# Decoder stack with routed experts: the place of one dense expert, the bias products, the mixes and the stores in the order of steps

**Profiler page.** The page is one execution under the profiler, slowest core; times in us unless marked ns, Lnnn a source line. Parts: engine busy times, 40 slices in busy tenths (PEclk is TensorE's granted clock), DMA queues, the critical chain, the costliest instruction groups (busy, mean ns, idle before and its releaser), DMA issues. The chain is left out here.

```text
span 575.7 us, 18798 instructions; the slowest of 8 cores (572.9 to 575.7 us)
## 1 busy us (share of the span) xinstructions
PE 526.5 (91%) x7494; PEld 415.5 (72%) x7494; DVE 435.5 (76%) x1081; ACT 335.6 (58%) x703; POOL 249.2 (43%) x354
## 2 busy tenths in 40 slices
PE   3889889999999999999999999899989987979994
PEld 2556556686878787787886767678866776869984
DVE  2998888878877966886865989995888899825752
ACT  1477686554535335353443548678888884728752
POOL 0245646512110302230469975738734543524550
PEclk9999899999999999999999999999999999999999
DMA  7353002000002000000000412210000000121212
GB/s 215 83 131 149 17 24 93 2 3 2 2 1 67 2 1 3 2 3 2 1 2 2 147 39 75 85 48 2 1 3 3 3 3 2 34 58 44 71 47 79
DMA packets 12229, 22.31 MB, mean 39 GB/s; under 512 B 2616, under 2 KB 9152, under 8 KB 11440
## 3 DMA queue, kind: packets, MB, share of 16 engines
q1 hardware_dynamic: 11152, 19.05, 11.2%
q0 software_dynamic: 992, 2.06, 1.1%
HBM read 18.52 MB, written 3.88 MB: 39 GB/s over the span
## 5 line engine op out<-in xcount | busy, mean ns | idle before, releaser
L1690 POOL TENSOR_SCALAR rstd<-stat 128x2 f32<-128x2 f32 x52 | 11.8, 227 | 216.5 <-DVE stat L1263 215.7
L1133 ACT ACTIVATE pT<-work 128x512 f32<-128x512 f32 x128 | 69.0, 597 | 53.5 <-PE work L864 52.7
L1398 DVE TENSOR_REDUCE top<-sc 128x16 f32<-128x1024 f32 x64 | 76.4, 1217 | 9.6 <-PE sc L842 6.5
L1411 DVE TENSOR_TENSOR probs<-sc,top 128x1024 f32<-128x1024 f32 x64 | 77.5, 1216 | 1.4 <-PE work L864 1.0
L1124 ACT ACTIVATE probs<-probs 128x1024 f32<-128x1024 f32 x64 | 66.9, 1055 | 12.6 <-DVE probs L1411 12.2
L864 PE MATMUL work<-const,probs 128*128 128x128 f32 x512 | 67.8, 276 | 4.2 <-ACT probs L1124 3.8
L1714 POOL TENSOR_SCALAR rows_out<-raw,stat,rstd 128x128 f32<-128x128 f32 x88 | 70.2, 807 | 2.4
L864 PEld LDWEIGHTS work<-const,probs 128*128 128x128 f32 x512 | 56.2, 141 | 11.5 <-ACT probs L1124 6.1
L757 PE MATMUL work<-hT,w_sb 128*128 128x256 f32 x192 | 48.2, 383 | 0.0
L1314 DVE TENSOR_SCALAR keys<-work,col 128x256 f32<-128x256 f32 x64 | 30.8, 483 | 22.9 <-PE work L757 22.8
L1079 ACT ACTIVATE keys<-work,col 128x256 f32<-128x256 f32 x64 | 30.2, 475 | 28.6 <-PE work L757 28.5
(11 more groups left out here) (190 smaller groups left out, 1149.8 us busy)
## 6 DMA issues: line engine op xcount, KB each, us to landing
w_sb<-weights SPq DMA_DIRECT2D x9, 512.0 KB, 4.4
w_sb<-weights SPq DMA_DIRECT2D x2, 1024.0 KB, 8.1
w_sb<-weights SPq DMA_DIRECT2D x1, 2048.0 KB, 9.1
row<-rows SPq DMA_DIRECT2D x1, 1344.0 KB, 9.4
w_sb<-weights SPq DMA_DIRECT2D x1, 1280.0 KB, 5.7
xs<-no_rows SPq DMA_DIRECT2D x4, 315.9 KB, 3.8
c_tok<-xs SPq DMA_DIRECT2D x19, 66.5 KB, 1.9
probs<-ys SPq DMA_DIRECT2D x3, 256.0 KB, 3.3
```

The lines of the kernel that those rows point to most:

```text
L1133: nc.scalar.activation(pT[:, u % 2, 4 * half:4 * half + 4, :], bank, ACT.Copy)\
L1398: nc.vector.tensor_reduce(top[:, u % 2, :].rearrange("p (g j) -> p g j", g=RG), shift_operands(u)[0], X_AXIS, ALU.max).then_inc(max_done, 1)
L1411: nc.vector.tensor_tensor(probs4, S4, top4, ALU.subtract).then_inc(scores_read, 1)
```

**Starting point.**

| what | value |
|---|---|
| time, median of 3 runs | 578.85 us (lowest 578.32) |
| profiled execution's own time | 577.48 us |
| its span on the slowest core | 575.7 us |
| spans of the 8 cores | 572.9 to 575.7 us |
| TensorE matmul busy | 526.5 us (91%) |
| VectorE, ScalarE, GpSimd busy | 76%, 58%, 43% |
| DMA `probs<-ys` (step `back`), 3 of 256 KB | 3.3 us from issue to landing |
| DMA `out<-raw` (step `store`), 4 of 128 KB | 2.0 us from issue to landing |

**Reference program.**

```python
h = _ln(x, ln_g, ln_b)
vals, idx = jax.lax.top_k(h @ rw.T + rb, K)                     # K = 2 of 8 experts
gates = jax.nn.softmax(vals, axis=-1)
h1 = gelu(einsum('nd,efd->enf', hf, fc1_w) + fc1_b[:, None, :]) # 128 -> 512
eo = einsum('enf,edf->end', h1, fc2_w) + fc2_b[:, None, :]      # 512 -> 128
mixed = (gathered * gates_f[..., None]).sum(axis=1)
return x + mixed
```

**Patch.** Only `ORDER` changes. `gate_bias:4` and `add_bias:4`, which stood behind `give:0`, then expert 5 with the bias steps of units 5, 6 and 7, which stood behind `give:18`, now stand ahead of `tile_turn:0`. The three mixes stand between `expert_up:7.3` and `expert_down:7.3`. The stores, which SyncE issues in the order 2, 1, 0, 3, come in the order 0, 1, 2, 3 (they stay behind `back:2` in the list of that engine, the only one that has them).

```diff
-stats:10.1 ctx_turn:7.3 max:7.0 back:1 back:2 exp:6.6 exp:6.7 pv:6.4 store:2 recip:6.4 store:1 residual:6.3 v:7.0
-scores:7.0 back_turn:6.4 pv:6.5 scale:6.4 k:7.1 back_turn:6.5 out_turn:6.4 recip:6.5 store:0 turn:6.6 rstd:10.2
+stats:10.1 ctx_turn:7.3 max:7.0 back:1 back:2 store:0 store:1 store:2 store:3 exp:6.6 exp:6.7 pv:6.4 recip:6.4
 ...
-gates_turn:3 add_bias:2 expert_down:4.3 gate_bias:3 add_bias:3 tile_turn:0 tile_turn:1 tile_up:0 tile_turn:2 tile_up:1
-tile_turn:3 tile_up:2 tile_down:0 tile_fetch:4 tile_turn:4 give:0 gate_bias:4 add_bias:4 tile_up:3 tile_down:1
+gates_turn:3 add_bias:2 expert_down:4.3 gate_bias:3 add_bias:3 gate_bias:4 add_bias:4 expert_up:5.3 gate_bias:5
+add_bias:5 expert_down:5.3 gate_bias:6 add_bias:6 gate_bias:7 add_bias:7 tile_turn:0 tile_turn:1 tile_up:0 tile_turn:2
+tile_up:1 tile_turn:3 tile_up:2 tile_down:0 tile_fetch:4 tile_turn:4 give:0 tile_up:3 tile_down:1 tile_fetch:5
 ...
-give:15 tile_up:18 tile_down:16 give:16 tile_down:17 give:17 tile_down:18 give:18 gate_bias:5 add_bias:5 expert_up:5.3
-gate_bias:6 expert_down:5.3 add_bias:6 expert_up:6.3 gate_bias:7 expert_down:6.3 add_bias:7 expert_up:7.3
-expert_down:7.3 mix:0 mix:1 mix:2
+tile_up:18 tile_down:16 give:16 tile_down:17 give:17 tile_down:18 give:18 expert_up:6.3 expert_down:6.3 expert_up:7.3
+mix:0 mix:1 mix:2 expert_down:7.3
```

More of the change, by code:

```diff
@@ L190 @@
 out_turn:6.3 norm_turn:10.0 rstd:10.1 turn:6.4 q:7.0 norm:10.1 rows:16 rows:17 rows:18 back:0 add:6.3 turn:6.5
-stats:10.1 ctx_turn:7.3 max:7.0 back:1 back:2 exp:6.6 exp:6.7 pv:6.4 store:2 recip:6.4 store:1 residual:6.3 v:7.0
-scores:7.0 back_turn:6.4 pv:6.5 scale:6.4 k:7.1 back_turn:6.5 out_turn:6.4 recip:6.5 store:0 turn:6.6 rstd:10.2
-norm_turn:10.1 out_turn:6.5 scale:6.5 residual:6.4 pv:6.6 residual:6.5 turn:6.7 exp:7.0 max:7.1 back_turn:6.6
-norm:10.2 add:6.4 q:7.1 out_turn:6.6 store:3 pv:6.7 turn:7.0 back_turn:6.7 residual:6.6 shift:7.0 scores:7.1 add:6.5
@@ L195 @@
[L195 to L199, removed]
@@ L200 @@
-stats:11.0 v:7.3 max:7.6 rstd:11.0 recip:7.3 add:7.2 out_turn:7.2 scale:7.3 max:7.7 shift:7.6 add:7.3 pick:0
+stats:10.1 ctx_turn:7.3 max:7.0 back:1 back:2 store:0 store:1 store:2 store:3 exp:6.6 exp:6.7 pv:6.4 recip:6.4
+residual:6.3 v:7.0 scores:7.0 back_turn:6.4 pv:6.5 scale:6.4 k:7.1 back_turn:6.5 out_turn:6.4 recip:6.5 turn:6.6
+rstd:10.2 norm_turn:10.1 out_turn:6.5 scale:6.5 residual:6.4 pv:6.6 residual:6.5 turn:6.7 exp:7.0 max:7.1
+back_turn:6.6 norm:10.2 add:6.4 q:7.1 out_turn:6.6 pv:6.7 turn:7.0 back_turn:6.7 residual:6.6 shift:7.0 scores:7.1
@@ new lines @@
+add:6.5 recip:6.6 scale:6.6 stats:10.2 shift:7.1 recip:6.7 scale:6.7 add:6.6 exp:7.1 max:7.2 out_turn:6.7 add:6.7
+max:7.3 stats:10.3 rstd:10.3 shift:7.2 shift:7.3 ctx_turn:7.2 norm_turn:10.2 residual:6.7 turn:7.1 q:7.2 k:7.2
+recip:7.0 pv:7.0 norm:10.3 res:10.3 pv:7.1 v:7.1 res:10.2 exp:7.2 scale:7.0 k:7.3 back_turn:7.0 v:7.2 scores:7.2
+out_turn:7.0 turn:7.2 back_turn:7.1 norm_turn:10.3 max:7.4 exp:7.3 res:10.1 residual:7.0 out_turn:7.1 pv:7.2 q:7.3
+recip:7.1 scale:7.1 shift:7.4 residual:7.1 back_turn:7.2 add:7.0 max:7.5 turn:7.3 recip:7.2 add:7.1 scale:7.2
@@ L201 @@
+shift:7.5 stats:11.0 v:7.3 max:7.6 rstd:11.0 recip:7.3 add:7.2 out_turn:7.2 scale:7.3 max:7.7 shift:7.6 add:7.3 pick:0
 stats:11.1 exp:7.4 recip:7.4 scale:7.4 norm:11.0 recip:7.5 pick:1 scale:7.5 shift:7.7 add:7.4 pv:7.3 scores:7.3
@@ L210 @@
 tile_fetch:0 tile_fetch:1 tile_fetch:2 tile_fetch:3 expert_down:2.3 expert_down:3.3 gate_bias:2 expert_up:4.3
-gates_turn:3 add_bias:2 expert_down:4.3 gate_bias:3 add_bias:3 tile_turn:0 tile_turn:1 tile_up:0 tile_turn:2 tile_up:1
-tile_turn:3 tile_up:2 tile_down:0 tile_fetch:4 tile_turn:4 give:0 gate_bias:4 add_bias:4 tile_up:3 tile_down:1
-tile_fetch:5 tile_turn:5 give:1 tile_up:4 tile_down:2 tile_fetch:6 tile_turn:6 give:2 tile_up:5 tile_down:3
-tile_fetch:7 tile_turn:7 give:3 tile_up:6 tile_down:4 tile_fetch:8 tile_turn:8 give:4 tile_up:7 tile_down:5
@@ L215 @@
[L215 to L219, removed]
@@ new lines @@
+tile_turn:5 give:1 tile_up:4 tile_down:2 tile_fetch:6 tile_turn:6 give:2 tile_up:5 tile_down:3 tile_fetch:7
+tile_turn:7 give:3 tile_up:6 tile_down:4 tile_fetch:8 tile_turn:8 give:4 tile_up:7 tile_down:5 tile_fetch:9
+tile_turn:9 give:5 tile_up:8 tile_down:6 tile_fetch:10 tile_turn:10 give:6 tile_up:9 tile_down:7 tile_fetch:11
+tile_turn:11 give:7 tile_up:10 tile_down:8 tile_fetch:12 tile_turn:12 give:8 tile_up:11 tile_down:9 tile_fetch:13
+tile_turn:13 give:9 tile_up:12 tile_down:10 tile_fetch:14 tile_turn:14 give:10 tile_up:13 tile_down:11 tile_fetch:15
@@ L223 @@
+tile_turn:15 give:11 tile_up:14 tile_down:12 tile_fetch:16 tile_turn:16 give:12 tile_up:15 tile_down:13 tile_fetch:17
+tile_turn:17 give:13 tile_up:16 tile_down:14 tile_fetch:18 tile_turn:18 give:14 tile_up:17 tile_down:15 give:15
+tile_up:18 tile_down:16 give:16 tile_down:17 give:17 tile_down:18 give:18 expert_up:6.3 expert_down:6.3 expert_up:7.3
+mix:0 mix:1 mix:2 expert_down:7.3
 """
```

**Forecast.** TensorE was taken to bound the kernel where the change acts; filling its idle gap and shortening the tail moved the end from 575.7 to near 568.8, 6.9 us, so 578.85 - 6.9 = 572.0 us, 8 times in 10 between 569.8 and 575.6.

**After the run.** The kernel now needs 1.1% less time.

The changed kernel takes 572.88 us (median; 570.32 the lowest) against 578.32 us, and the ratio is 0.9887 with a 95% interval of 0.9864 to 0.9910: 6.5 us less (578.3 x 0.0113), between 5.2 and 7.9. The medians, with one slow execution in five on either side, are 5.4 us apart, and the ratio is of the executions that were not slow; its interval holds both figures. The profiled execution took 570.32 us, the fastest of all, with 568.5 us on the slowest core, now core 7, against 575.7 on core 3.

A forecast was written before the change was run, and what follows sets the result against it.

The forecast's parts named there:

- the sum: Whole kernel: the span ends near 568.8 against 575.7, 6.9 us earlier, so the time is 578.85 - 6.9 = 572.
- The idle time before the first tile would take 3.6 us of the block: TensorE before the first gathered tile: of some 5.7 us moved there, 3.6 us fills the 3.63 us gap.
- The tiles would begin near 517 and end at most 0.5 us later: Gathered tiles: the other 2 us delay the first transpose to about 517; the end slips at most half a microsecond.
- The clock would stay up and give back 1.5 to 2 us: First upper products of the gathered tiles: granted clock, 0.66 before, stays up and wins back 1.5 to 2 us.
- TensorE would end near 563.4: Tail: expert 5, three bias products and two bank waits go; 8.1 us after 555.3 gives 563.4, not 568.8.
- Mixes from 563 to 565.5, last store near 566.3, end at 568.8: Tail: rows land near 563, mixes take 2.5 us, two adds 0.8, last store 0.4 issue and 2 landing.
- The other side: Strongest way to end slower: the moved block meets waits, tiles slip 5.7 us, ys rows hold mixes and stores, about 581.

**Why the prediction came out as it did.**

The forecast was 572.0 us; measured were 572.88 us and 6.5 us less than before (5.2 to 7.9), where the sum had 6.9. The main cause of the 6.5 us is a shorter end of the kernel: mixes and stores no longer wait for TensorE's last products. The stretch from the end of the gathered tiles to the end of the span fell from 21.0 to 13.6 us (medians of the eight cores), while the tiles ended about where they had (553.3 before, 552.8 after). The larger part of it is that expert 5 of the last stream and three bias products left that end: with their block moved alone, the stretch fell to 14.5 us. The mixes and stores moved alone brought it to 16.7 us, and since both take away the same wait, the two do not add up. In the time each of the two alone did about as much as the other (575.06 us, ratio 0.9921, for the block; 573.98 us, ratio 0.9923, for mixes and stores), for the reason given under the first point below.

- **The idle time before the first tile would take 3.6 us of the block.** This holds for the core that it was read from and fails for half of the chip. Before, TensorE stood idle there for 3.6 to 4.6 us on four cores and for 0 to 1.2 us on the other four, which had lost clock near 488 us and arrived late. That idle time was also slack: it took up late arrivals. After the change the tiles begin when TensorE gets there, at 513.9 to 516.9, and a core that loses clock or waits earlier carries it to the end. In the kernel with the block alone, one such core began its tiles at 520.9 and ended at 573.4, when the others ended at 565.8 to 569.3: it had begun its expert products 2 to 4 us late, lost clock near 488 us and waited 1.6 us more for banks. On the kernel before, a core that began them as late and lost clock as well (core 0, 490.2) still began its tiles at 513.8. In three timed executions of the changed kernel the slowest core was at 570.6 to 571.3 us with a mean clock of 0.990 to 0.993, and cores at 0.997 and more were at 565.4 to 568.5. That this part of the difference comes from the clock near 488 us in those executions, too, is inferred from the mean clock: only the profiled ones show where it fell. One more of these bears it out: the changed kernel with 1.9 us of extra TensorE work near its very end is the same program up to there, and the two of its cores that lost clock near 488 us (0.67 and 0.80 in the window from 488 to 492) began their tiles at 520.3 and 518.8 and ended last, at 571.9 and 570.4, the others at 565.7 to 568.8.
- **The tiles would begin near 517 and end at most 0.5 us later.** On the slowest core they began at 516.90 and ended at 555.17, against 554.95. That this fits is in part luck: the slowest core is another one (7, not 3), and it was late in part because TensorE waited 1.28 us for VectorE, which the prediction did not have. Core 3 began its tiles at 514.16 and ended them at 552.43. The block, put at 5.7 us, took 5.1: from the first dense expert's product to the first tile, the idle time ahead of the tile left out, it was 21.5 us on the four cores that stood idle before, and 26.6 us after on the five that neither lost clock nor waited.
- **The clock would stay up and give back 1.5 to 2 us.** It stayed up: the window from 515 to 520 us has 1.00 and not 0.66. On the core that was read the tiles took 40.1 us before and 38.3 after, 1.8 us less, but half of it is not the clock's: on the cores whose clock was up they took 39.1 to 39.2 us before. So the clock is worth 0.9 us there (on the three other cores that stood idle 1.3 to 2.0, a second wait for rows included), and the other 0.9 us is that the bias product of unit 4 left the tiles, for which the sum gave nothing back. That the two make up the 1.5 to 2 us is luck. As a source of gain for the kernel the clock is small: the kernel before with 20 small matmuls in that gap had its first upper product in 1.16 us on every core and took as long as without them (ratio 0.9996, 0.9963 to 1.0029), which leaves room for 2.1 us at most.
- **TensorE would end near 563.4.** It ended at 562.52: four groups of products were put at 8.1 us and took 7.35.
- **Mixes from 563 to 565.5, last store near 566.3, end at 568.8.** They ran from 562.91 to 565.54, the last add ended at 566.19, the span at 568.5. That this comes within 0.3 us is in part luck: it is the fastest execution, and in the next three the slowest core ended at 570.6 to 571.3. One wait was missing from the sum: the rows do not all land at once, and on seven cores VectorE waited another 0.26 to 1.14 us for the third read ahead of the third mix. The rows that come back from `ys` hold the mixes, not TensorE: with 1.9 us more of TensorE work ahead of the last expert the stretch behind the tiles was 13.3 us, no longer than the 13.6 without.
- **What each part is worth was left open by the sum,** which took the parts as one. Mixes and stores alone took 4.3 us off the stretch behind the tiles, the block alone 6.5, both 7.3. With the block moved, the stores' order is worth 1.1 to 1.5 us (14.5 to 13.4 us without the mixes' move, 15.1 to 13.6 with it), and the mixes' place nothing that can be told from the spread of the cores (13.4 us with the mixes last, 13.6 with them ahead, where the cores of one kernel differ by 1.1 to 1.4).
- **The other side** (the tiles slip by the whole block) happened on single cores, for the reasons above and not by the block alone: one began its tiles at 520.9 us with the block moved alone, and in three further kernels with the block moved one did at 519.2 to 520.3. Even on the first of them the shorter end outweighed it, 573.4 us against the 575.7 of the slowest core before.

The last scatter, issued by GpSimd with 64 KB (128 x 128 f32), took 2.25 us from issue to landing in the changed kernel. The Trainium skill (DMA: Bandwidth & Descriptors, Anatomy of one DMA — SWDGE (gpsimd) path) puts a fixed cost of about 2.0 us on such a transfer whatever its size, and the bytes at 436 GB/s on top, which is an estimate of 2.15 us here. The trace agrees within 0.1 us. The store and the reads are issued by SyncE, and for them the numbers of the trace are used: 2.0 us for the store of 128 KB in the kernel before, and for a read of 256 KB, three in flight, 3.3 us in the kernel before and 3.83 us in the chain of the changed one.

**What to carry to other kernels.**

When an engine's end is shortened, look for the transfer path that runs beside it: its time, here last scatter, 2.25 us, read back, 3.83 us, mixes and store, is the new floor, and parts that each cut the old wait do not add up. Idle time before a stage is not only waste; it takes up late arrivals, so read its length on every core before filling it, and judge by the slowest core of several executions. Put stores in the order in which their data is ready, the one that is ready last at the end.

**What the runs showed of the hardware.**

The granted clock fell to half near 488 us on some cores and not on others, in one and the same execution and at the same place in the program; in the kernel before it did so on four cores of eight, in the changed kernel's profile on one (core 2, 0.84 and 0.74 in two windows of 4 us), and with the block moved alone on four. On core 0 of the kernel before the windows of 1 us from 488 have 1.00, 1.00, 0.56, 0.50, 0.50, 0.73 and 1.00; TensorE was busy for 0.36 and 0.44 us in the first two. Why some cores lost it and others not stays open.

VectorE sometimes stood 2.0 to 2.6 us before the second add of expert 4, for a releaser that the trace can't name and most of that time with the product finished. Here it is on core 7 of the kernel before, where TensorE was idle anyway:

```profile
508.87 0.48 PE L969 MATMUL work<-expert_b,vW 8*128 8x128 f32 x2
510.97 0.35 DVE L1673 SCALAR_TENSOR_TENSOR raw<-work,gates,raw 128x128 f32<-128x128 f32 x1 [2.46 <-remote]
```

and on core 7 of the changed kernel, where it held a PSUM bank and with it TensorE:

```profile
511.97 0.35 DVE L1673 SCALAR_TENSOR_TENSOR raw<-work,gates,raw 128x128 f32<-128x128 f32 x1 [2.58 <-remote]
...
512.38 1.56 PE L1014 MATMUL work<-hT,w_sb 128*128 128x256 f32 x6 [1.28 <-DVE raw L1673]
```

What VectorE waits for there was not tried, and stays open. It is a second way, beside the clock, in which the filled gap made a wait visible that had cost nothing.
